# Two of four weight matrices turned inside the first row instead of in setup

## The chip, the cores and the metric

The kernel runs on one core of a Trainium2 chip. The metric is the device time of one launch in microseconds, as the median of several runs. A profile of one execution shows what each engine did: TensorE (PE), VectorE (DVE), ScalarE (ACT), GpSimd (POOL) and the queue of SyncE (SP), which here only issues transfers.

## The reference

What is computed, cut to its core, for x and ctx_1024 of 16 rows x 256 tokens x 512 channels, 16 heads of 32 and 8 experts:

```python
Q, K, V = proj(_layernorm(x), wq), proj(ctx, wk), proj(ctx, wv)      # proj(x, w, b) = x @ w.T + b
attn = softmax(where(causal, Q @ K.T * scale, -inf))                 # per head
x = x + tanh(g_xattn) * ((attn @ V) @ wo_w.T + wo_b)
scores = softmax(_layernorm(x) @ Wr)                                 # per expert the 1024 best tokens
x = x + tanh(g_ffn) * scatter_add(G * (gelu(X_in @ W1 + b1) @ W2 + b2))
```

Each projection needs its weights transposed (`w.T`). Everything is in float32; the kernel gets this precision from TensorE by splitting each operand into a high and a low half and adding three products.

## The kernel before

The program has three phases, each a block in which every engine has its own instruction list; a barrier of all engines stands between blocks. `attention_phase` makes x after attention and the router's scores, `selection_phase` picks tokens, `expert_phase` runs the experts. The change touches only `attention_phase` and the block that it begins with, `weights_setup`.

`weights_setup` loads the four weight matrices (1 MB each, as four quarters of 128 x 512) in the order wq, wk, wv, wo, and behind them x and ctx of row 0. GpSimd makes the identity and the mask and issues the small loads. For each matrix TensorE turns 16 blocks of 128 x 128 into PSUM banks (line 860), ScalarE copies each bank as the high half (`w_hi`, line 839), and VectorE subtracts it to get the low half (`w_lo`, line 847). Tanh of the gates and the scaling of the bias bo by it (lines 835 and 828) are also in setup.

The attention block then takes steps i from -1 to 16. Step i prepares the next row ("P"), attends to row i ("A") and finishes row i - 1 ("U"). A table, FILLS, lays projections and transposes between the heads. Step -1 has no heads, only the preparation of row 0, in the table's order: CT0, CT1 (ctx transposed), XT0, K0, XT1, Q0, V0, K1, V1. CT and XT are transposes (line 707), K0, K1 and Q0 project two blocks of 128 channels each, V0 and V1 project the values of 128 tokens each (all line 685). ScalarE turns the results of K0, Q0 and K1 into `qk` and `KT_hi` or `QT_hi` (lines 435 and 445), VectorE makes `KT_lo` and `QT_lo` (537) and evacuates V0 and V1 (544). SP then copies K and Q into stacked form with 12 transfers each (line 303). Behind V1, VectorE takes the LayerNorm statistics of row 1 (`ln1`, lines 511 and 516), then masks the scores of head 0 (line 490). TensorE computes the scores of heads 0 and 1 (lines 648 and 649) once the stacked K and Q are there, and turns head 0's exponentials (line 658). Each engine works strictly in the order of its list; semaphores order the engines against each other.

The banks in PSUM are: two for scores (S), two for turned exponentials (PT), two for attention output (O), two for the projections (W). The names `rows`, `xn2T` and `x1` are SBUF buffers of the steps that finish a row.

## Time and profile before

| | us |
|---|---|
| median of 3 runs | 2293.15 (2292.25 to 2300.0) |
| the profiled execution | 2289.92 |
| its span, first to last instruction | 2288.2 |
| TensorE busy in the span | 2164.9 (95%) |
| VectorE, ScalarE, GpSimd busy | 1413.6, 1241.9, 408.6 |

The profiled execution's time is 1.7 us above its span, for what lies around the first and last instruction. Rows of the trace name engine, line of the kernel, operation, what is written and read, and in brackets the idle time ahead of it and what ended it. The granted clock is the TensorE clock that the chip allowed, as a share of 2.4 GHz: it has the levels 1.00 and 0.50.

### The profile page before, as it was taken

To read this page: it belongs to the slowest core of one execution; us is meant where nothing else is said; L and a number is where in the kernel's file an instruction comes from. 1 tells how busy PE (TensorE), PEld (TensorE's weight loads), DVE (VectorE), ACT (ScalarE), POOL (GpSimd) and SP (SyncE) were. 2 spreads that over 40 slices of the span, in tenths; PEclk is the share of its full clock that TensorE was granted. 3 is DMA by queue.
4 is the path that set the end of the run, shared out by engine and by line. 5 is a ranking of instruction groups with operands and counts; after the bars stand their busy time and mean duration, and the time that the engine had idled before them with its cause. 6 is when DMAs were issued, how large, how long until landed. Compare 5 with 4: busy or idle time off the path is not lost. (4 is left out here: it accounts for less than half of the span.)

```text
span 2288.2 us, 37444 instructions
## 1 busy us (share of the span) xinstructions
PE 2164.9 (95%) x12327; PEld 1874.0 (82%) x12327; DVE 1413.6 (62%) x3437; ACT 1241.9 (54%) x2349; POOL 408.6 (18%) x375
## 2 busy tenths in 40 slices
PE   5999999999999961999999999999999999999997
PEld 5999999999999851788888888888888788788886
DVE  3455545555455456757767757757757757757654
ACT  3566666665666522546546546546546546546543
POOL 1122332223322121002012102102102102102102
PEclk8899999999999975999999999999999999999999
DMA  4345434454444311134334334334334324324314
GB/s 152 93 115 144 119 111 121 118 143 119 113 119 118 98 66 47 60 97 118 82 102 125 74 102 125 79 97 125 84 93 125 90 87 125 93 88 120 97 52 97
DMA packets 147729, 236.27 MB, mean 103 GB/s; under 512 B 21312, under 2 KB 54224, under 8 KB 147536
## 3 DMA queue, kind: packets, MB, share of 16 engines
q1 hardware_dynamic: 132880, 199.50, 29.4%
q0 software_dynamic: 14656, 34.37, 7.9%
q8 instruction: 100, 1.64, 0.3%
q14 instruction: 93, 0.76, 0.1%
HBM read 149.77 MB, written 33.69 MB: 80 GB/s over the span
## 5 line engine op out<-in xcount | busy, mean ns | idle before, releaser
L1779 PE MATMUL bank<-w_hi,h_hi 128*128 128x512 f32 x1024 | 401.5, 392 | 2.8 <-DVE w_lo L1550 2.8
L1779 PE MATMUL bank<-w_hi,h_lo 128*128 128x512 f32 x1024 | 398.7, 389 | 0.0
L1779 PE MATMUL bank<-w_lo,h_hi 128*128 128x512 f32 x1024 | 398.6, 389 | 0.0
L1769 PE MATMUL bank<-x_hi,w_hi 128*128 128x512 f32 x896 | 355.1, 396 | 13.1 <-DVE x_lo L1489 7.8
L1769 PE MATMUL bank<-x_hi,w_lo 128*128 128x512 f32 x896 | 349.9, 391 | 0.0
L1769 PE MATMUL bank<-x_lo,w_hi 128*128 128x512 f32 x896 | 349.7, 390 | 0.0
L490 DVE CUSTOM_DVE_ANT_0 E<-bank,mask 128x128 f32<-128x128 f32 (+1 forms) x512 | 162.1, 354 | 214.2 <-PE bank L649 212.3
L464 ACT ACTIVATE ET<-bank 128x384 f32<-128x384 f32 x256 | 124.2, 485 | 201.5 <-PE bank L658 201.3
L1779 PEld LDWEIGHTS bank<-w_hi,h_hi 128*128 128x128 f32 x1024 | 192.3, 188 | 44.3 <-DVE h_lo L1558 4.0
L1779 PEld LDWEIGHTS bank<-w_hi,h_lo 128*128 128x128 f32 x1024 | 192.2, 188 | 40.1
L1779 PEld LDWEIGHTS bank<-w_lo,h_hi 128*128 128x128 f32 x1024 | 192.4, 188 | 38.9
L1769 PEld LDWEIGHTS bank<-x_hi,w_hi 128*128 128x128 f32 x896 | 168.6, 188 | 55.8 <-DVE x_lo L1489 8.2
L1240 POOL DMA_INDIRECT out_x<-y,picks_out x64 | 112.3, 1755 | 540.5 <-DVE y L1590 509.1
L1769 PEld LDWEIGHTS bank<-x_hi,w_lo 128*128 128x128 f32 x896 | 168.6, 188 | 36.1
L1769 PEld LDWEIGHTS bank<-x_lo,w_hi 128*128 128x128 f32 x896 | 168.8, 188 | 33.6
L1550 DVE TENSOR_TENSOR w_lo<-w_raw,w_hi 128x512 fp32r<-128x512 f32 x256 | 175.3, 685 | 17.7 <-ACT w_hi L1316 17.4
L1316 ACT ACTIVATE w_hi<-w_raw 128x512 fp32r<-128x512 f32 x256 | 158.5, 619 | 9.8 <-DMA w_raw<-in_L_ffn_W 9.6
L1350 ACT ACTIVATE h_second<-h_second,b 128x512 f32<-128x512 f32 x128 | 92.6, 723 | 123.7 <-DVE h_second L1582 123.7
L1327 ACT ACTIVATE h_hi<-h_second 128x512 fp32r<-128x512 f32 x128 | 80.9, 632 | 102.8 <-issue 75.7
L658 PE MATMUL bank<-ident,E 128*128 128x128 f32 x768 | 131.1, 280 | 5.8 <-ACT E L409 5.6
L1558 DVE TENSOR_TENSOR h_lo<-h_second,h_hi 128x512 fp32r<-128x512 f32 x128 | 88.9, 694 | 75.7 <-ACT h_hi L1327 74.1
L408 ACT ACTIVATE E<-E,least 128x128 f32<-128x128 f32 x256 | 102.3, 400 | 51.2 <-DVE least L490 47.6
(234 smaller groups left out, 4646.2 us busy)
## 6 DMA issues: line engine op xcount, KB each, us to landing
w_raw<-in_L_ffn_W SPq DMA_DIRECT2D x256, 256.0 KB, 2.7
w_raw<-in_L_ffn_W SPq DMA_DIRECT2D x64, 512.0 KB, 5.0
K_stacked<-KT_hi SPq DMA_DIRECT2D x256, 64.0 KB, 2.5
Q_stacked<-QT_hi SPq DMA_DIRECT2D x256, 64.0 KB, 2.0
token_rows<-rows SPq DMA_DIRECT2D x16, 520.0 KB, 3.0
xin<-in_x SPq DMA_DIRECT2D x16, 512.0 KB, 4.1
cin<-in_ctx SPq DMA_DIRECT2D x16, 512.0 KB, 4.8
K_stacked<-KT_lo SPq DMA_DIRECT2D x128, 64.0 KB, 2.4
```

The costliest lines, as they stand in the source:

```text
L408: act.activation(E[e][:, 0:P], E[e][:, 0:P], ACT.Exp, bias=least[e][:, 0:1], scale=-1.0)
L464: act.activation(ET[n % 2][:], PT[n % 2][:, 0:3 * P], ACT.Copy).then_inc(et_done, 1)
L490: ins = dve.tensor_tensor_reduce(out=E[e][:, lo:hi], in0=S[e][:, lo:hi], in1=mask[:, (1 - t) * P:2 * P], scale=-SCALE, scalar=-MASKED, op0 ...
L658: ins = pe.transpose(PT[n % 2][:, k * P:(k + 1) * P], E[n % 2][:, k * P:(k + 1) * P], ident[:])
L1240: pool.indirect_dma_start(out=out_rows, out_offset=bass.IndirectOffsetOnAxis(ap=picks_out[th][:, t:t + 1], axis=0), in_=y[:, t, :], in_off ...
L1316: act.activation(w2_hi[s % RING][:], raw2[s % 2][:], ACT.Copy).then_inc(w2_hi_done, 1)
L1327: act.activation(h_hi[s % RING][:], src[:] if s < HB else src, ACT.Copy).then_inc(h_hi_done, 1)
L1350: act.activation(tile, tile, ACT.Gelu, bias=b1[:, bass.ds(e, 1), m]).then_inc(h_done, 1)
L1550: dve.tensor_tensor(w2_lo[s % RING][:], raw2[s % 2][:], w2_hi[s % RING][:].bitcast(F32), ALU.subtract).then_inc(w2_ready, 1)
L1558: dve.tensor_tensor(h_lo[s % RING][:], src, h_hi[s % RING][:].bitcast(F32), ALU.subtract).then_inc(h_ready, 1)
L1769: ins = pe.matmul(ACC[at][:, :], l[:, k, :], r[:, x, k, :], start=(at in OPEN and i == 0), stop=(i == 5), skip_group_check=True)
L1779: return pe.matmul((R, Q)[th][t][:, :], x[s % RING][:, cols], w[s % RING][:, :], start=(m == 0 and n == 0), stop=(m == HB - 1 and n == 2))
```

## The change

Setup's block turns and splits wk and wq only, in this order. SP issues wk, ctx of row 0, wq, x of row 0, and then wv and wo, which land not in buffers of their own but in `rows`, `xn2T` and `x1`, idle until row 0 is finished. wv is turned by TensorE just ahead of V0 and wo just ahead of V1, into the four banks O and PT; ScalarE and VectorE split them at the same places of their lists. V0 waits for all of wv's split, the first turning of exponentials for wo's. Tanh moves to the end of step -1 on ScalarE, and the scaling of bo behind row 1's normalisation on GpSimd. Each engine waits for the small loads at the head of the attention block. The two gates are now loaded ahead of the two wide biases.

```diff
-        def load_first(sp):
-
-            sp.dma_start(xin[0][:], x_v[0]).then_inc(x_in[0], 16)
-            sp.dma_start(cin[0][:], c_v[0]).then_inc(c_in[0], 16)
-
-        const_ready = sem("const_ready")
-        weights_setup(nc, a, const_ready, ident, mask, half, bq, bk, bv, bo, wr, tanh_g, w_hi, w_lo, names, psum,
-                      load_first, sem)
-
         x1 = [sb(f"x1{p}", [P, TPB, D]) for p in range(2)]
+        rows = [sb(f"rows{p}", [P, TPB, ROW]) for p in range(2)]
+        xn2T = sb("xn2T", [P, TPB, KB, P])
+
+        def load_first(sp, what):
+
+            to, src, semaphore = {"x": (xin, x_v, x_in), "ctx": (cin, c_v, c_in)}[what]
+            sp.dma_start(to[0][:], src[0]).then_inc(semaphore[0], 16)
+
+
+
+        raw_late = {"wv": [rows[c // TPB][:, c % TPB, 0:D] for c in range(KB)],
+                    "wo": [xn2T[:, c].rearrange("p k s -> p (k s)") for c in range(TPB)] +
+                          [x1[1][:, t, :] for t in range(TPB)]}
+        small_in, gate_ready, bo_ready = sem("small_in"), sem("gate_ready"), sem("bo_ready")
+        w_in = {n: sem(n + "_in") for n in names}
+        w_turned, w_hi_done, w_lo_done = map(sem, ("w_turned", "w_hi_done", "w_lo_done"))
+        SMALL = 16 * 7
...
+        LATE_NAMES = ("wv", "wo")
+        late_banks = [*O, *PT]
+
+        def late_block(name, k):
+
+            return 2 * KB + LATE_NAMES.index(name) * KB + k
...
+                if i == 0:
+                    pool.wait_ge(gate_ready, 1)
+                    pool.wait_ge(small_in, SMALL)
+                    pool.tensor_scalar(bo[:], bo[:], tanh_g[:, 0:1], None, ALU.mult).then_inc(bo_ready, 1)
+                    pool.wait_ge(bo_ready, 1)
...
+            def split_high(name):
+
+                for k in range(KB):
+                    act.wait_ge(w_turned, late_block(name, k) + 1)
+                    act.activation(w_hi[name][:, k, :], late_banks[k][:, :], ACT.Copy).then_inc(w_hi_done, 1)
+
+            act.wait_ge(small_in, SMALL)
...
+                        if at_start(i) and what in ("V0", "V1"):
+                            split_high("wv" if what == "V0" else "wo")
...
+                    act.activation(tanh_g[:], tanh_g[:], ACT.Tanh).then_inc(gate_ready, 1)
...
+                    if i == 1 and t == 0:
+                        dve.wait_ge(gate_ready, 1)
...
+            def split_low(name):
+
+                for k in range(KB):
+                    dve.wait_ge(w_hi_done, late_block(name, k) + 1)
+                    dve.tensor_tensor(w_lo[name][:, k, :], late_banks[k][:, :], w_hi[name][:, k, :].bitcast(F32),
+                                      ALU.subtract).then_inc(w_lo_done, 1)
+
+            dve.wait_ge(small_in, SMALL)
...
+                            if at_start(i) and what in ("V0", "V1"):
+                                split_low("wv" if what == "V0" else "wo")
...
+            def turn_weights(name):
+
+                pe.wait_ge(w_in[name], 16 * KB)
+                for k in range(KB):
+                    f = late_block(name, k)
+                    if name == "wo":
+                        pe.wait_ge(w_lo_done, f - KB + 1)
+                    for c in range(KB):
+                        ins = pe.transpose(late_banks[k][:, c * P:(c + 1) * P], raw_late[name][c][:, k * P:(k + 1) * P],
+                                           ident[:])
+                    ins.then_inc(w_turned, 1)
+
+            pe.wait_ge(small_in, SMALL)
...
+                        if i == 0 and n == 0:
+                            pe.wait_ge(w_lo_done, 4 * KB)
...
+                        if at_start(i) and what in ("V0", "V1") and not part:
+                            turn_weights("wv" if what == "V0" else "wo")
+                        if at_start(i) and what == "V0" and not part:
+                            pe.wait_ge(w_lo_done, 3 * KB)
...
+        names = ("wk", "wq")
...
-            for n in names:
+            for n, what in zip(names, ("ctx", "x")):
                 src = a[f"L0_xattn_{n}_w"].rearrange("(f p) d -> p f d", p=P)
                 for f in range(KB):
                     sp.dma_start(raw[n][:, f], src[:, f]).then_inc(w_in[n], 16)
-            load_first(sp)
+                load_first(sp, what)
+            for n, blocks in raw_late.items():
+                src = a[f"L0_xattn_{n}_w"].rearrange("(f p) d -> p f d", p=P)
+                for f in range(KB):
+                    sp.dma_start(blocks[f], src[:, f]).then_inc(w_in[n], 16)
...
+                pool.dma_start(bk[:], a["L0_xattn_wk_b"].rearrange("(f p) -> p f", p=P)).then_inc(small_in, 16)
                 pool.dma_start(bq[:], a["L0_xattn_wq_b"].rearrange("(f p) -> p f", p=P)).then_inc(small_in, 16)
-                pool.dma_start(bk[:], a["L0_xattn_wk_b"].rearrange("(f p) -> p f", p=P)).then_inc(small_in, 16)
                 pool.dma_start(wr[:], a["L0_ffn_Wr"].rearrange("(k p) e -> p k e", p=P)).then_inc(small_in, 16)
+            pool.dma_start(tanh_g[:, 0:1], a["g_xattn"].partition_broadcast(P)).then_inc(small_in, 16)
+            pool.dma_start(tanh_g[:, 1:2], a["g_ffn"].partition_broadcast(P)).then_inc(small_in, 16)
             pool.dma_start(bv[:], a["L0_xattn_wv_b"].partition_broadcast(P)).then_inc(small_in, 16)
-            pool.dma_start(bo_raw[:], a["L0_xattn_wo_b"].partition_broadcast(P)).then_inc(small_in, 16)
-            pool.dma_start(gates[:, 0:1], a["g_xattn"].partition_broadcast(P)).then_inc(small_in, 16)
-            pool.dma_start(gates[:, 1:2], a["g_ffn"].partition_broadcast(P)).then_inc(small_in, 16)
-            pool.wait_ge(small_in, 16 * small)
-            pool.wait_ge(gate_ready, 1)
-            pool.tensor_scalar(bo[:], bo_raw[:], tanh_g[:, 0:1], None, ALU.mult).then_inc(bo_ready, 1)
...
-                if n == len(names) - 1:
-                    act.wait_ge(small_in, 16 * small)
-                    act.activation(tanh_g[:], gates[:], ACT.Tanh).then_inc(gate_ready, 1)
...
-                    if f >= len(W):
-                        pe.wait_ge(w_lo_done, f - len(W) + 1)
```

On TensorE, in step -1 around V0, before (behind Q0's last product stands V0's first):

```order
L685 MATMUL bank<-xnT_hi,wq_lo 128x256
L685 MATMUL bank<-wv_hi,cT_hi 128x512
L685 MATMUL bank<-wv_lo,cT_hi 128x512
L685 MATMUL bank<-wv_hi,cT_lo 128x512
L685 MATMUL bank<-wv_hi,cT_hi 128x512
```

and in the changed kernel:

```order
L730 MATMUL bank<-xnT_hi,wq_lo 128x256
L808 MATMUL bank<-ident,rows 128x128 x16
L730 MATMUL bank<-wv_hi,cT_hi 128x512
L730 MATMUL bank<-wv_lo,cT_hi 128x512
L730 MATMUL bank<-wv_hi,cT_lo 128x512
```

The 16 transposes of wv, which lies in `rows`, stand between Q0 and V0; those of wo stand likewise between K1 and V1.

On VectorE, from the first transposed context of step -1 to the first masked scores (line 490), before:

```order
L530 TENSOR_TENSOR cT_lo<-bank,cT_hi 128x512 x2
L530 TENSOR_TENSOR xnT_lo<-bank,xnT_hi 128x512
L537 TENSOR_TENSOR KT_lo<-qk,KT_hi 128x512
L530 TENSOR_TENSOR xnT_lo<-bank,xnT_hi 128x512
L537 TENSOR_TENSOR QT_lo<-qk,QT_hi 128x512
L544 TENSOR_TENSOR V<-bank,bv 128x16x32
L537 TENSOR_TENSOR KT_lo<-qk,KT_hi 128x512
L544 TENSOR_TENSOR V<-bank,bv 128x16x32
L511 BN_STATS stats<-xin 128x6 x2
L516 BN_AGGR mv<-stats 128x2 x2
L490 ISA E,least<-bank,mask 128x128
```

and from the low half of Q0 on in the changed kernel (line 522 masks the scores there):

```order
L569 TENSOR_TENSOR QT_lo<-qk,QT_hi 128x512
L628 TENSOR_TENSOR wv_lo<-bank,wv_hi 128x512 x4
L576 TENSOR_TENSOR V<-bank,bv 128x16x32
L569 TENSOR_TENSOR KT_lo<-qk,KT_hi 128x512
L628 TENSOR_TENSOR wo_lo<-bank,wo_hi 128x512 x4
L576 TENSOR_TENSOR V<-bank,bv 128x16x32
L543 BN_STATS stats<-xin 128x6 x2
L548 BN_AGGR mv<-stats 128x2 x2
L522 ISA E,least<-bank,mask 128x128
```

The splits of wv and wo stand ahead of the evacuations of V0 and V1, and all of it ahead of the statistics of row 1 and the first masking.

On SP, setup's loads before:

```order
L804 DMA wq_raw<-in_L_xattn_wq_w 128x512 x4
L804 DMA wk_raw<-in_L_xattn_wk_w 128x512 x4
L804 DMA wv_raw<-in_L_xattn_wv_w 128x512 x4
L804 DMA wo_raw<-in_L_xattn_wo_w 128x512 x4
L181 DMA xin<-in_x 128x2x512
L182 DMA cin<-in_ctx 128x2x512
```

and in the changed kernel:

```order
L865 DMA wk_raw<-in_L_xattn_wk_w 128x512 x4
L186 DMA cin<-in_ctx 128x2x512
L865 DMA wq_raw<-in_L_xattn_wq_w 128x512 x4
L186 DMA xin<-in_x 128x2x512
L870 DMA rows<-in_L_xattn_wv_w 128x512 x4
L870 DMA xn2T<-in_L_xattn_wo_w 128x512 x2
L870 DMA x<-in_L_xattn_wo_w 128x512 x2
```

The same bytes are issued; the two matrices that setup turns stand at places 1 and 3, and the inputs ahead of the other two.

## Rows read from the trace of the kernel before

**Rows 1.** The page's head: span and instructions.

```profile
span 2288.2 us, 37444 instructions
```

**Rows 2.** Stretches: start:end, length, busy us (instructions) by engine, granted clock, DMA share, GB/s.

```profile
0.00:25.70 25.70, 10.94 (x64) 10.10 (x64) 10.40 (x16) 10.17 (x18) 7.51 (x17) 0.93 0.64 225
25.70:57.30 31.60, 20.68 (x116) 18.65 (x116) 11.13 (x29) 7.38 (x15) 3.52 (x5) 0.81 0.34 92
...
102.90:700.00 597.10, 595.05 (x4609) 565.28 (x4610) 319.36 (x1259) 372.20 (x878) 160.66 (x144) 1.00 0.44 121
```

**Rows 3.** Timeline of setup: start, duration, engine, instructions merged, idle time before.

```profile
7.41 3.65 PE L860 MATMUL bank<-ident,wq_raw 128*128 128x128 f32 x16 [7.41 <-DMA wq_raw<-in_L_xattn_wq_w]
...
11.58 1.97 PE L860 MATMUL bank<-ident,wk_raw 128*128 128x128 f32 x16 [0.52 <-DMA wk_raw<-in_L_xattn_wk_w]
...
12.27 2.06 ACT L839 ACTIVATE wk_hi<-bank 128x512 fp32r<-128x512 f32 x4 [0.58 <-PE bank L860]
12.90 2.48 DVE L847 TENSOR_TENSOR wk_lo<-bank,wk_hi 128x512 fp32r<-128x512 f32 x4 [0.49 <-ACT wk_hi L839]
...
18.12 3.58 PE L860 MATMUL bank<-ident,wv_raw 128*128 128x128 f32 x16 [4.57 <-DMA wv_raw<-in_L_xattn_wv_w]
...
21.61 1.45 DVE L847 TENSOR_TENSOR wv_lo<-bank,wv_hi 128x512 fp32r<-128x512 f32 x2 [0.17 <-ACT wv_hi L839]
...
22.97 2.47 DVE L847 TENSOR_TENSOR wo_lo<-bank,wo_hi 128x512 fp32r<-128x512 f32 x4
...
25.76 1.07 PE L707 MATMUL bank<-ident,cin 128*128 128x128 f32 x8 [2.32 <-PEq L788]
```

**Rows 4.** Loads: issues and us to landing, for wv's quarters and the last small load.

```profile
L804 SPq DMA_DIRECT2D wv_raw<-in_L_xattn_wv_w x4: 481/687/1136, 4.8 to 7.5; - x4
...
DMA to landing us min/median/max: 8.3/8.5/10.6
...
6.00 0.89 SPq L804 DMA_DIRECT2D wv_raw<-in_L_xattn_wv_w  x1
...
wv_raw<-in_L_xattn_wv_w SPq DMA_DIRECT2D x1, 256.0 KB, 8.4
...
6.30 0.58 POOL L825 DMA_DIRECT2D gates<-in_g_ffn  x1
...
gates<-in_g_ffn POOLq DMA_DIRECT2D x1, 0.5 KB, 9.6
```

**Rows 5.** Timeline of step -1 and the first head, by engine.

```profile
39.06 0.55 PE L685 MATMUL bank<-xnT_hi,wq_hi 128*128 128x256 f32 x1 [2.57 <-DVE xnT_lo L530]
...
43.29 0.40 PE L685 MATMUL bank<-wv_hi,cT_hi 128*128 128x512 f32 x1
...
44.42 0.63 ACT L445 ACTIVATE QT_hi<-qk 128x512 fp32r<-128x512 f32 x1
...
48.91 0.40 PE L685 MATMUL bank<-wv_hi,cT_hi 128*128 128x512 f32 x1
...
50.04 0.63 ACT L445 ACTIVATE KT_hi<-qk 128x512 fp32r<-128x512 f32 x1
...
51.85 0.69 DVE L544 TENSOR_TENSOR V<-bank,bv 128x512 f32<-128x512 f32 x1 [0.46 <-PE bank L685]
...
53.91 0.25 DVE L516 BATCH_NORM_AGGREGATE mv<-stats 128x2 f32<-128x6 f32 x2 [0.17 <-DVE stats L511]
...
55.13 0.33 PE L648 MATMUL bank<-K_stacked,Q_stacked 96*128 96x128 f32 x1 [3.31 <-DMA Q_stacked<-QT_lo]
...
55.82 0.29 DVE L490 CUSTOM_DVE_ANT_0 E<-bank,mask 128x128 f32<-128x128 f32 x1 [1.66 <-PE bank L649]
...
57.35 0.90 PE L658 MATMUL bank<-ident,E 128*128 128x128 f32 x3 [1.40 <-ACT E L409]
```

**Rows 6.** Stretches at the low clock: columns as in rows 2.

```profile
39.00:41.90 2.90, 2.84 (x13) 2.87 (x14) 0.00 (x0) 0.00 (x0) 0.00 (x0) 0.50 0.38 90
79.50:93.00 13.50, 13.50 (x58) 12.92 (x59) 4.70 (x24) 5.34 (x14) 7.42 (x5) 0.50 0.52 136
```

More of the change, by code:

```diff
@@ L177, in attention_phase @@
         c_v = a["ctx_1024"].rearrange("b (t p) d -> b p t d", p=P)
-        def load_first(sp):
-            sp.dma_start(xin[0][:], x_v[0]).then_inc(x_in[0], 16)
-            sp.dma_start(cin[0][:], c_v[0]).then_inc(c_in[0], 16)
-        const_ready = sem("const_ready")
-        weights_setup(nc, a, const_ready, ident, mask, half, bq, bk, bv, bo, wr, tanh_g, w_hi, w_lo, names, psum,
-                      load_first, sem)
-        x1 = [sb(f"x1{p}", [P, TPB, D]) for p in range(2)]
+        x1 = [sb(f"x1{p}", [P, TPB, D]) for p in range(2)]
+        rows = [sb(f"rows{p}", [P, TPB, ROW]) for p in range(2)]
[10 more added lines that the diff above has]
+        SMALL = 16 * 7
+        weights_setup(nc, a, ident, mask, half, bq, bk, bv, bo, wr, tanh_g, w_hi, w_lo, raw_late, psum, load_first,
+                      small_in, w_in, w_turned, w_hi_done, w_lo_done, sem)
         xn = sb("xn", [P, TPB, D])
@@ L205, in attention_phase @@
         rsum = sb("rsum", [P, TPB * HPB])
-        rows = [sb(f"rows{p}", [P, TPB, ROW]) for p in range(2)]
-        xn2T = sb("xn2T", [P, TPB, KB, P])
         stats1 = sb("stats1", [P, TPB, 6])
@@ L781, in attention_phase, with weights_setup @@
         return stored
-def weights_setup(nc, a, const_ready, ident, mask, half, bq, bk, bv, bo, wr, tanh_g, w_hi, w_lo, names, W, load_first,
-                  sem):
+def weights_setup(nc, a, ident, mask, half, bq, bk, bv, bo, wr, tanh_g, w_hi, w_lo, raw_late, W, load_first,
+                  small_in, w_in, w_turned, w_hi_done, w_lo_done, sem):
     ctx = ExitStack()
     with ctx:
+        names = ("wk", "wq")
         raw = {n: ctx.enter_context(nc.sbuf_tensor(n + "_raw", [P, KB, D], F32)) for n in names}
-        gates = ctx.enter_context(nc.sbuf_tensor("gates", [P, 2], F32))
-        bo_raw = ctx.enter_context(nc.sbuf_tensor("bo_raw", [P, D], F32))
-        w_in = {n: sem(n + "_in") for n in names}
-        small_in, cleared, ident_ready = map(sem, ("small_in", "cleared", "ident_ready"))
-        gate_ready, bo_ready = sem("gate_ready"), sem("bo_ready")
-        w_turned, w_hi_done, w_lo_done = map(sem, ("w_turned", "w_hi_done", "w_lo_done"))
+        cleared, ident_ready, const_ready = map(sem, ("cleared", "ident_ready", "const_ready"))
         block = ctx.enter_context(nc.Block())
-        small = 7
         @block.sync
         def _(sp):
-            for n in names:
+            for n, what in zip(names, ("ctx", "x")):
                 src = a[f"L0_xattn_{n}_w"].rearrange("(f p) d -> p f d", p=P)
@@ L818, in _ @@
             with nc.allow_non_contiguous_dma(reason="512 words of each bias"):
+                pool.dma_start(bk[:], a["L0_xattn_wk_b"].rearrange("(f p) -> p f", p=P)).then_inc(small_in, 16)
                 pool.dma_start(bq[:], a["L0_xattn_wq_b"].rearrange("(f p) -> p f", p=P)).then_inc(small_in, 16)
[L820 removed]
                 pool.dma_start(wr[:], a["L0_ffn_Wr"].rearrange("(k p) e -> p k e", p=P)).then_inc(small_in, 16)
+            pool.dma_start(tanh_g[:, 0:1], a["g_xattn"].partition_broadcast(P)).then_inc(small_in, 16)
+            pool.dma_start(tanh_g[:, 1:2], a["g_ffn"].partition_broadcast(P)).then_inc(small_in, 16)
             pool.dma_start(bv[:], a["L0_xattn_wv_b"].partition_broadcast(P)).then_inc(small_in, 16)
[L823 to L828 removed]
+            pool.dma_start(bo[:], a["L0_xattn_wo_b"].partition_broadcast(P)).then_inc(small_in, 16)
         @block.scalar
@@ L838, in _ @@
                     act.wait_ge(w_turned, f + 1)
-                    act.activation(w_hi[name][:, k, :], W[f % len(W)][:, :], ACT.Copy).then_inc(w_hi_done, 1)
+                    act.activation(w_hi[name][:, k, :], W[f][:, :], ACT.Copy).then_inc(w_hi_done, 1)
         @block.vector
@@ L846, in _ @@
                     dve.wait_ge(w_hi_done, f + 1)
-                    dve.tensor_tensor(w_lo[name][:, k, :], W[f % len(W)][:, :], w_hi[name][:, k, :].bitcast(F32),
+                    dve.tensor_tensor(w_lo[name][:, k, :], W[f][:, :], w_hi[name][:, k, :].bitcast(F32),
                                       ALU.subtract).then_inc(w_lo_done, 1)
@@ L856, in _ @@
                     f = n * KB + k
-                    if f >= len(W):
-                        pe.wait_ge(w_lo_done, f - len(W) + 1)
                     for c in range(KB):
-                        ins = pe.transpose(W[f % len(W)][:, c * P:(c + 1) * P],
+                        ins = pe.transpose(W[f][:, c * P:(c + 1) * P],
                                            raw[name][:, c, k * P:(k + 1) * P], ident[:])
```

## The prediction

> **What bounds the kernel now.** I read the stretches first. In the span of 2288.20 us [rows 1] TensorE is busy for 595.05 of the 597.10 us from 102.90 to 700.00, but only for 10.94 of the first 25.70 us and 20.68 of the next 31.60 [rows 2]. The steady part is bound by TensorE, and nothing in it is touched. The change works in the first two stretches, where TensorE waits for loads, for ScalarE's and VectorE's split of turned weights, for the first row's projections and for the stacking DMAs. What counts is when the first head's scores are masked (VectorE, 55.82) and turned (TensorE, 57.35) [rows 5]; behind that point one chain of heads runs, and a shift there moves the end by as much, unless the clock goes another way.
>
> Setup runs thus [rows 3]: wq's turning starts when its weights land, 7.41, and at the first pace takes 3.65 us. wk lands at 11.5, and its turning and splitting take from 11.58 to 15.38 (12.90 and 2.48), 3.80 us. TensorE then waits for wv until 18.12. wv's last split ends at 23.06 (21.61 and 1.45), 4.94 us after its start: the turning alone took 3.58 us for the 16 transposes that cost wk 1.97. wo's last split ends at 25.44 (22.97 and 2.47). The next stage starts on TensorE at 25.76, so the handover takes 0.32 us.
>
> **What is removed: half of setup.** Setup now ends with the split of its second set, wq. SP's queue issues four quarters of wk, ctx (as large as two quarters), four quarters of wq, x, then wv and wo. wq's last quarter is thus the 10th of its size in the queue; before, the 10th was wv's second, issued at 6.00 and landed 8.4 us later, at 14.4 [rows 4]. Its neighbours limit this: the 8th (wk's last) was there at 11.5, the 12th (wv's last) was issued at 7.5 and landed after 10.6 us, at 18.1 [rows 3, 4]. I take 14.4. TensorE has then waited since 11.06, some 3.3 us; the nearest row is the one at 18.12, where the turning after a wait of 4.57 us went at nearly half pace, so I take wv's 4.94 us: 14.4 + 4.94 + 0.32 = 19.66, a **gain of 6.1 us** against 25.76. Bounds: with wk's 3.80 us it is 7.2; with the 12th quarter's 18.1 it is 2.4; with wq there as soon as TensorE is free (then wk's pattern, 15.38 + 0.32 = 15.7) it is 10.1.
>
> x comes right behind wq, in the places of the 11th and 12th quarter, at 18.1 at the latest, and ctx ahead of it: both are there at 19.66. The slowest small load landed 9.6 us after 6.30 [rows 4], near 15.9, so the new waits on the small loads at the head of each engine's row work cost nothing; gates now go ahead of the two wide biases and all of them keep some 3 us in hand. SP issues as many bytes as before and its last issue of setup lies at 13.5, ahead of 19.66. x and ctx of row 1, issued behind wv and wo, are wanted only by the second LayerNorm, over 30 us later.
>
> **What is kept.** From the first transposes of ctx to the end of Q0 (25.76 to 43.29) instructions and waits are the same, and the weights of wv are long there. This shifts as a block.
>
> **What is added before V0.** All times here are on the clock of the kernel before, with Q0's end at 43.29. TensorE turns wv (1.9 us), but ScalarE is occupied: it must first finish Q0's QT_hi, at 45.05 (44.42 and 0.63) [rows 5]. From the first high half to the last low half of four blocks is 3.11 us (wk, 12.27 to 15.38) [rows 3]: 48.16. V0 waits for all four, so it starts **4.9 us late**, and TensorE stands idle for about 3.0 of them. The stacking of K and Q is not delayed: SP's queue depends on KT and QT, which come ahead of the split on ScalarE and VectorE. TensorE waited for its last DMA until 55.13 and then started the first scores [rows 5].
>
> **What is added before V1.** V0 and K1 together take 5.62 us (43.29 to 48.91), now to 53.8. Turning wo takes 1.9 us as wk's did, to 55.7 (no wait: its banks were freed by wv's split), V1 some 2.8 us (48.91 to its evacuation at 51.85, less a latency), to 58.5. Beside that: ScalarE ended KT_hi of K1 at 50.67 (50.04 and 0.63), 1.76 us after K1, now 55.56; wo's split adds 3.11, to 58.67. VectorE then evacuates V1 and does row 1's LayerNorm statistics ahead of the first masking; that was 51.85 to 54.16 (53.91 and 0.25), 2.31 us, with 1.66 us of slack before 55.82. Now it ends at 61.0 and the scores have been there since 59: the masking starts at 61.0 and not 55.82, **5.2 us late**. So the cover that hid V1 and the LayerNorm, TensorE's wait for the stacking until 55.13, is used up, and a piece of VectorE work that was hidden becomes the last one.
>
> **The clock in these gaps.** After 2.57 us without a matmul, ahead of 39.06 [rows 5], the granted clock from 39.00 to 41.90 was 0.50, which is 1.2 of 2.4 GHz [rows 6]; after that the mean over 25.70 to 57.30, 0.81, needs long parts at full clock [rows 2]. The idle 3.0 us ahead of V0 are longer, so I expect 1.2 GHz again at V0's start; those 2.9 us at half speed cost 1.4 against full speed, and a longer wait may cost a little more: I take 1.7 us, between 0 and 2.4 (all of V0 at half speed). Sum: 5.2 + 1.7 = **6.9 us lost**.
>
> Tanh, two columns wide, moves behind wo's split, where ScalarE then waits for the masking. The scaling of bo, on GpSimd, moves behind row 1's normalisation, whose result is wanted by TensorE some 5 us later than it is ready. VectorE's one new wait for the gate finds it long set. These I cost at nothing.
>
> **Sum.** 6.9 - 6.1 = +0.8 us. The profiled execution took 2289.92 us, 1.7 over its span [rows 1]; it becomes 2290.7. The median of the runs, 2293.15, lies 3.2 above that execution, so I forecast 2294.0. Without the low clock at either place the sum is 5.2 - 7.2 = -2.0.
>
> **Rivals.**
> (A) Weights land early. If what held the later weights back was not the bytes ahead of them, wq is there at 11.06 and the gain is 10.1: net -3.2, **2290.0**. For it: the 10th quarter is only 3.4 us from that point. Against: the 8th was there only at 11.5. The Trainium skill, "DMA: Bandwidth & Descriptors", section "Anatomy of one DMA", gives about 2.0 us plus bytes over 436 GB/s; by that, as an estimate, ten quarters of 256 KB are there some 8 us after 0.8, and this rival holds. The trace disagrees: eight of them took until 11.5.
>
> (B) Slower: the clock stays low. In 79.50 to 93.00 TensorE was busy all of the 13.50 us and the clock was still 0.50 [rows 6]. If the 3.0 us ahead of V0 start such a stretch, V0, K1, wo's turning and V1 take 11.2 + 3.6 + 5.1 us instead of 10.3 and the masking starts at 70.4: 14.6 late, net +8.5, **2301.7**. It decides at V0's end: if the clock is still 0.50 there, this is it; with wq as late as 18.1 it gives 2305. Against: the stretch from 39.06 was over after some 3 us, about V0's length.
>
> The skill's page "TensorE: Matmul & The Clock Gate", section "What's actually happening", says that sustained busy time brings the array back to full speed. By that rule alone B could not be; the stretch from 79.50 disagrees.
>
> (C) The later low stretch goes. If the new phase of the work avoids the fall ahead of those 13.50 us, up to half of them, 6.75 us, comes back: net -6, **2287.2**. Nothing in the profile says that it would, and as little that no new one comes.
>
> **How the numbers follow.** Forecast 0.58, A 0.12, B 0.14, C 0.12, something else 0.04. The range goes from just below C, 2286.5, to B, 2301.5. A measurement tells about 0.5% from no change, 11.5 us: 2281.7 to 2304.6. No case reaches the lower bound (0.03 for what I don't see); B with a late wq reaches the upper (0.05). So faster 0.03, same 0.92, slower 0.05.
>
> **What would show it.** TensorE's first transposes of ctx near 19.7, with the wait for wq's DMA ending near 14.4; V0's first matmul 4.9 us behind Q0's last; the granted clock 0.50 there and 1.00 by K1; after V1 no wait for a stacking DMA, but one on VectorE's statistics, and the first turning of a head near 58.2 in the new trace. Wrong would be: wq before 12 (A), V0 less than 4 us behind Q0, or scores still held by the stacking.

## The result and the profile after

| | before | changed |
|---|---|---|
| median of 20 runs, us | 2291.98 (2286.51 to 2300.0) | 2298.39 (2290.87 to 2302.67) |
| ratio of the two, 95% interval | | 1.0024 (1.0015 to 1.0033) |
| the profiled execution | 2289.92 | 2290.87 |
| mean granted clock | 0.972 (the profiled execution) | 0.970 (all 20) |

The changed kernel is 5.5 us slower by the ratio, with 3.4 to 7.6 as the interval. That is inside the 0.5% that was called no change, and four to nine times the 0.8 us that the sum gave. The profiled execution is the fastest of the changed kernel's 20, so its trace shows where the work now stands, but not the whole loss. Two more profiles of the same kernel (`a_again`, `a_third`, below) show the rest.

The head of the page, against [rows 1]:

```profile
span 2289.1 us, 37448 instructions
```

Stretches of the changed kernel, with the columns of [rows 2]: setup, the preparation of row 0 up to the first turning of exponentials, V0, a later stretch at the low clock, and the steady part.

```profile
0.00:21.70 21.70, 7.21 (x32) 6.58 (x33) 5.62 (x11) 6.06 (x9) 5.93 (x16) 0.84 0.76 265
21.70:57.10 35.40, 22.75 (x148) 20.81 (x148) 15.70 (x37) 11.36 (x24) 1.94 (x4) 0.90 0.34 92
42.70:48.00 5.30, 5.30 (x33) 4.76 (x34) 0.69 (x1) 0.00 (x0) 0.00 (x0) 1.00 0.42 105
79.00:95.50 16.50, 16.50 (x68) 15.34 (x67) 4.55 (x23) 5.88 (x15) 7.42 (x5) 0.50 0.43 108
103.00:700.00 597.00, 595.24 (x4595) 564.14 (x4594) 318.12 (x1254) 371.45 (x876) 160.84 (x144) 1.00 0.43 120
```

Setup ends at 21.70 instead of 25.70, but the next stretch is 35.40 us long instead of 31.60. The steady part is as before, 595.24 busy of 597.00: the buffers that now hold raw weights first cost the rows nothing.

Timeline of setup, as in [rows 3], then one issue on SP's queue and that DMA's time to landing, as in [rows 4]:

```profile
6.99 3.53 PE L917 MATMUL bank<-ident,wk_raw 128*128 128x128 f32 x16 [6.99 <-DMA wk_raw<-in_L_xattn_wk_w]
...
16.20 3.68 PE L917 MATMUL bank<-ident,wq_raw 128*128 128x128 f32 x16 [5.68 <-DMA wq_raw<-in_L_xattn_wq_w]
...
21.70 1.07 PE L752 MATMUL bank<-ident,cin 128*128 128x128 f32 x8 [1.82 <-PEq L854]
...
5.10 1.75 SPq L865 DMA_DIRECT2D wq_raw<-in_L_xattn_wq_w  x1
...
wq_raw<-in_L_xattn_wq_w SPq DMA_DIRECT2D x1, 256.0 KB, 11.1
```

wq's last quarter is issued at 5.10 and is there 11.1 us later, at 16.2, where the forecast had 14.4. TensorE idles for 5.68 us, then turns wq in 3.68 us, the slow pace that was assumed. The first transposes of ctx come at 21.70, so setup gave 4.1 us and not 6.1. (Over all profiles of the two kernels it is less: 25.76 and 24.70 before, 21.70, 21.99 and 21.87 now, 3.4 us between the means.)

The transfers pause just there: the same 2 us of both kernels, columns of [rows 2], first of the kernel before, then of the changed one.

```profile
9.00:11.00 2.00, 2.00 (x10) 1.65 (x8) 1.52 (x3) 1.32 (x3) 0.00 (x0) 1.00 0.91 344
```

```profile
9.00:11.00 2.00, 1.52 (x8) 1.24 (x6) 1.68 (x3) 1.60 (x3) 0.00 (x0) 1.00 0.35 118
```

344 GB/s have become 118; before and after that the changed kernel moves 222 and 322. Every profile of the kernels below that start with wk's load has this pause (117 to 167 GB/s from 9 to 11 us), and both profiles of the kernel before have not (344 and 330). What makes it was not tried.

Timeline of row 0's preparation and the first head, against [rows 5]:

```profile
37.77 1.91 PE L808 MATMUL bank<-ident,rows 128*128 128x128 f32 x16
...
39.44 2.04 ACT L483 ACTIVATE wv_hi<-bank 128x512 fp32r<-128x512 f32 x4
...
40.17 2.48 DVE L628 TENSOR_TENSOR wv_lo<-bank,wv_hi 128x512 fp32r<-128x512 f32 x4
...
42.70 0.50 PE L730 MATMUL bank<-wv_hi,cT_hi 128*128 128x512 f32 x1 [3.02 <-DVE wv_lo L628]
...
50.88 2.47 DVE L628 TENSOR_TENSOR wo_lo<-bank,wo_hi 128x512 fp32r<-128x512 f32 x4
...
53.00 0.22 PE L693 MATMUL bank<-K_stacked,Q_stacked 96*128 96x128 f32 x1
...
53.27 0.68 DVE L576 TENSOR_TENSOR V<-bank,bv 128x512 f32<-128x512 f32 x1
...
53.87 1.27 DVE L543 BATCH_NORM_STATS2 stats<-xin 128x6 f32<-128x512 f32 x2
...
55.32 0.25 DVE L548 BATCH_NORM_AGGREGATE mv<-stats 128x2 f32<-128x6 f32 x2 [0.17 <-DVE stats L543]
...
55.53 0.29 DVE L522 CUSTOM_DVE_ANT_0 E<-bank,mask 128x128 f32<-128x128 f32 x1
...
57.15 0.52 PE L703 MATMUL bank<-ident,E 128*128 128x128 f32 x3 [3.52 <-ACT E L430]
```

Q0 now ends at 37.77. V0 starts 4.93 us behind that, of which TensorE is idle for 3.02, held by the last low half of wv. The scores at 53.00 carry no wait in brackets: the stacking DMAs, for which TensorE waited 3.31 us before [rows 5], are there. VectorE runs without a pause from wo's split over V1's evacuation and the statistics to the masking at 55.53, and TensorE then waits 3.52 us for the exponentials instead of 1.40. From Q0's end to the masking it is 17.76 us (55.53 - 37.77), before 12.53 (55.82 - 43.29): 5.23 us more, against 5.2 forecast.

One thing did not stay as it was. From the first transposes of ctx to V0's old place, the end of Q0, it was 17.53 us (43.29 - 25.76) and is now 16.07 (37.77 - 21.70): the low clock that the kernel before had from 39.00 on did not come here. That luck hides 1.5 us. With V0 at full clock as well, it is why the turning lies at 57.15, ahead of the 58.2 that was expected, although wq was late.

The clock is the part that this profile does not show typically. At V0 it was 1.00 here, and 0.50 was expected.

### The profile page after: what moved, and what is told of

Same layout as the page of the kernel before. It is cut to its first block and busy times, and to the rows that moved or that the text cites. A ratio compares the mean times of both kernels' runs of the same rounds, so it can differ in the third digit from the quotient of the medians.

```text
span 2289.1 us, 37448 instructions
## 1 busy us (share of the span) xinstructions
PE 2163.5 (95%) x12327; PEld 1871.0 (82%) x12327; DVE 1414.1 (62%) x3437; ACT 1242.9 (54%) x2349; POOL 409.3 (18%) x375
## 5 line engine op out<-in xcount | busy, mean ns | idle before, releaser
L1607 DVE TENSOR_TENSOR w_lo<-w_raw,w_hi 128x512 fp32r<-128x512 f32 x256 | 175.3, 685 | 17.6 <-ACT w_hi L1373 17.3
L1373 ACT ACTIVATE w_hi<-w_raw 128x512 fp32r<-128x512 f32 x256 | 158.5, 619 | 10.5 <-DMA w_raw<-in_L_ffn_W 10.1
```

The lines of the kernel that those rows point to most:

```text
L1373: act.activation(w2_hi[s % RING][:], raw2[s % 2][:], ACT.Copy).then_inc(w2_hi_done, 1)
L1607: dve.tensor_tensor(w2_lo[s % RING][:], raw2[s % 2][:], w2_hi[s % RING][:].bitcast(F32), ALU.subtract).then_inc(w2_ready, 1)
```

## The experiments

Kernels of one group ran on one chip beside the same runs of the kernel before, and ratios go by these: b_again, a_again, keep and early on one chip; keep2, swap, order and best on a second, where the changed kernel itself did not run; a_third, keep_v0, keep_turn and best2 on a third. "Turning" is the start of head 0's first turning of exponentials in row 0, from the span's start. A row's period is the time from that turning to the next row's; in the rows behind row 1 it is 47.8 us, save where one more stretch at the low clock falls. Six of the 14 profiles, of both kernels, have one there, and a row or two of 48.2 to 50.2 us with it.

### Is it the kernel or the run: both kernels again, without an edit

Kernel before, `b_again`:

> The kernel before, unchanged, as the measure of noise and for its clock. In the profile of before the mean granted clock was 0.972, in that of the changed kernel 0.973, but the other executions of the changed kernel lie mostly at 0.966 to 0.970 and 5 to 10 us higher. Theory T1 (the two new waits of TensorE often bring the low clock): before stays at 2292 +- 2 us with a mean clock of 0.971 to 0.974 in nearly all executions. Rival T2 (a low clock that comes and goes whatever the kernel): clocks from 0.966 to 0.974 here too, and a ratio of 1.000.

Changed kernel, `a_again`:

> The changed kernel again. T1: 2296 to 2300 us, and a profile with a clock below 0.972 shows 0.50 at V0's start or at the first turning of exponentials, where the profile of after showed 1.00. T2: the extra low clock lies in places that the change does not touch. First turning of head 0 at 57 us if the clock stays, 59 to 62 if it falls ahead of V0.

Changed kernel beside the last three experiments, `a_third`:

> The changed kernel on the same chip as the three that follow. The run keep2 filled both new waits and cost no time at the first turning (57.1 us), and its median fell to that of the kernel before (2293.1 against 2293.3), but it ran on another chip than the changed kernel's 2298.5. T1: 2297 to 2300 here too, row 0 (first turning to that of row 1) 49.5 to 51 us. If the chip made the difference, within 1.5 us of the kernel before.

| | median | before, same chip | ratio (95%) | mean clock | profiled execution | turning | row 0, row 1 |
|---|---|---|---|---|---|---|---|
| kernel before, first profile | 2291.98 | | | 0.972 (this execution) | 2289.92 | 57.4 | 48.8, 47.7 |
| b_again | 2291.65 | 2292.72 | 0.9998 (0.9986 to 1.0009) | 0.972 | 2300.56 | 56.3 | 50.7, 50.6 |
| changed, first profile | 2298.39 | 2291.98 | 1.0024 (1.0015 to 1.0033) | 0.970 | 2290.87 | 57.2 | 49.5, 49.4 |
| a_again | 2298.54 | 2292.72 | 1.0028 (1.0015 to 1.0041) | 0.969 | 2303.11 | 58.6 | 50.6, 50.6 |
| a_third | 2298.91 | 2291.14 | 1.0038 (1.0023 to 1.0052) | 0.969 | 2295.70 | 61.0 | 50.6, 49.4 |

The difference between the kernels is real, 0.24 to 0.38% in three comparisons. But single executions of one kernel lie further apart than the kernels do, and they follow the mean clock: over the executions of the kernel before, the time falls by about 1.3 us for each 0.001 of clock. The changed kernel has 0.0023 less of it over all its executions whose clock is known (0.9695 over 39 against 0.9718 over 103). The ranges overlap: a single execution of the kernel before has 0.965 to 0.976, so the low clock comes and goes in both, as the rival of this experiment said, and only the mean tells them apart. Three stretches of `a_again`, with the columns of [rows 2]: V0, the first turning, and one far into the rows.

```profile
42.70:46.00 3.30, 3.30 (x10) 2.62 (x11) 0.00 (x0) 0.00 (x0) 0.00 (x0) 0.67 0.42 106
57.60:64.00 6.40, 5.43 (x26) 5.47 (x27) 1.73 (x8) 3.40 (x9) 6.09 (x4) 0.50 0.18 45
...
252.20:258.80 6.60, 6.60 (x26) 5.88 (x25) 2.75 (x15) 1.65 (x5) 1.35 (x2) 0.50 0.07 26
```

And of `a_third`, V0 and the first turning:

```profile
46.20:49.40 3.20, 3.20 (x9) 2.52 (x8) 0.00 (x0) 0.00 (x0) 0.00 (x0) 0.50 0.41 104
60.00:66.50 6.50, 5.47 (x27) 5.50 (x27) 1.83 (x10) 3.42 (x9) 6.19 (x4) 0.50 0.18 45
```

So the low clock behind the wait for wv does come, in two of three profiles, and another stands at the first turning, in all three. The waits themselves are the same to 0.01 us: the row ahead of V0 in `a_again`, and of the first turning in `a_third`:

```profile
42.60 0.51 PE L730 MATMUL bank<-wv_hi,cT_hi 128*128 128x512 f32 x1 [3.02 <-DVE wv_lo L628]
```

```profile
61.03 0.88 PE L703 MATMUL bank<-ident,E 128*128 128x128 f32 x3 [3.53 <-ACT E L430]
```

The second of these is not new. The kernel before has it in both of its profiles, from 55.6 to 62.4 and (`b_again`) from 55.3 to 62.1, behind waits of only 1.40 and 1.50 us at the first turning:

```profile
55.60:62.40 6.80, 5.40 (x27) 5.11 (x26) 1.98 (x10) 3.06 (x8) 4.14 (x2) 0.50 0.44 107
```

What the change brought is the stretch at V0. It can be priced: from V0's first matmul to the first scores it is 10.30 us in `after`, where V0 ran at full clock (42.70 to 53.00), and 11.83 and 11.82 in `a_again` and `a_third`, so 1.5 us. `b_again`'s profile, low also for 17 us from 79.2, took 2300.56; it missed what was expected of it, and its median did not.

### Filling the two waits, first try: keep

22 dummy matmuls of the identity ahead of V0's wait and 28 ahead of the first turning, into banks that nobody reads there. The same edit with other numbers makes `keep2`, and one half of it each `keep_v0` and `keep_turn`.

```diff
                         if at_start(i) and what == "V0" and not part:
+                            for _ in range(22):
+                                pe.matmul(S[1][:, 3 * P:4 * P], ident[:], ident[:], start=True, stop=True)
                             pe.wait_ge(w_lo_done, 3 * KB)
...
                             pe.wait_ge(w_lo_done, 4 * KB)
+                            keep_running(KB - 1, 28)
                         turn(i, n)
```

> The changed kernel with 22 small matmuls of the identity ahead of the wait for wv's split and 28 ahead of the first turning of exponentials, so that TensorE is busy in both new waits; results of them are not used. T1: the low clock there is gone, the time falls by 4 to 6 us against the changed kernel, to 2292 to 2294. T2: within 1.5 us of the changed kernel.

Measured: 2298.81, ratio 1.0023 (1.0009 to 1.0037), the time of the changed kernel. From the timeline of `keep`:

```profile
39.08 5.08 PE L841 MATMUL bank<-ident 128*128 128x128 f32 x44
...
54.67 6.46 PE L793 MATMUL bank<-ident 128*128 128x128 f32 x56
...
60.96 0.49 PE L703 MATMUL bank<-ident,E 128*128 128x128 f32 x3
```

The dummies are too many: a float32 matmul of 128 columns, unlike a transpose, is two instructions of 0.115 us each, so 22 take 5.08 us where the wait was 3. The turning comes at 61.0, some 3.8 us later than without them in `after`'s profile. Yet the time is that of the changed kernel, so something was given back, and the clock shows what: its mean over the 12 executions is 0.971 against 0.969 in `a_again` on the same chip, and at V0 and at the first turning there is no stretch at the low clock. At 1.3 us per 0.001 that is some 3 us, about what the overlong fill costs. The time that was expected did not come, but as a test of the theory the run does not speak against it.

### The fill with the right length: keep2, keep_v0, keep_turn

12 ahead of V0 and 14 ahead of the first turning (`keep2`), and each alone.

> As the run named keep, but with 12 and 14 matmuls instead of 22 and 28: there each took twice the time assumed, 5.08 and 6.46 us, so V0 started 1.7 us late and the first turning 3.8 us late (61.0 against 57.2), and the time still stayed that of the changed kernel. T1 (idle TensorE in the two new waits is what costs, by the low clock in row 0): first turning at 57.2 to 57.8, row 0 in 48 us as there (49.5 and 50.6 in the two profiles of the changed kernel), the median 2 to 4 us below the changed kernel's, 2294.5 to 2296.5. T2: 2297 to 2299, and the row periods are those of the changed kernel.

> Only the wait ahead of V0 is filled, with 12 matmuls. T1a (the wait ahead of the first turning does the harm, as the low clock then lies in heads 0 to 2 of row 0): time as the changed kernel's, row 0 at 49.5 to 51. T1b (the wait ahead of V0 does it): 2293 to 2294.

> Only the wait ahead of the first turning is filled, with 14 matmuls. T1a: 2293 to 2295, row 0 at 45 to 48 us. T1b: as the changed kernel. If each wait does half, both lie near 2296.

| | median | before, same chip | ratio (95%) | mean clock | turning | row 0, row 1 |
|---|---|---|---|---|---|---|
| keep2, both | 2293.10 | 2293.32 | 1.0000 (0.9986 to 1.0013) | 0.972 | 57.1 | 45.3, 50.1 |
| keep_v0, 12 ahead of V0 | 2290.54 | 2291.14 | 0.9998 (0.9988 to 1.0008) | 0.973 | 59.8 | 48.7, 49.4 |
| keep_turn, 14 ahead of the turning | 2291.31 | 2291.14 | 1.0005 (0.9993 to 1.0017) | 0.973 | 59.0 | 47.3, 50.5 |

From `keep2`'s timeline, the two fills and the turning behind the second:

```profile
39.62 2.84 PE L841 MATMUL bank<-ident 128*128 128x128 f32 x24
...
53.55 3.32 PE L793 MATMUL bank<-ident 128*128 128x128 f32 x28
...
57.13 0.55 PE L703 MATMUL bank<-ident,E 128*128 128x128 f32 x3 [0.27 <-ACT E L430]
```

The turning is at the same place as in `after` (57.13 against 57.15), with 0.27 us of idle time ahead of it instead of 3.52, and at full pace. No data is there earlier and more work is done, and still each of the three kernels is at the time of the kernel before. Against `a_third` on the same chip (2298.91) that is 8.4 us for `keep_v0` and 7.6 for `keep_turn`. From Q0's end to the masking it is 17.73 us in `keep2`, 17.76 in `keep_v0` and 19.31 in `keep_turn`, against 17.76 in `after`. **So a part of the loss is not late data: the masking is no earlier, and with work laid into either wait the loss is gone, within some 3 us either way.** More came back than the 2 to 4 us expected of both fills, and neither of the ways to share it between the waits came (one wait alone, or half from each): each fill alone brings all, and both together bring no more.

One stretch of `keep_v0` that begins at V0, columns of [rows 2]:

```profile
43.00:56.00 13.00, 12.65 (x87) 11.40 (x85) 6.07 (x11) 4.65 (x11) 0.00 (x0) 1.00 0.34 86
```

With the fill V0, K1, wo's turning and V1 run at full clock. `keep_turn`, where the wait of 3 us ahead of V0 stays, has its V0 at the low clock:

```profile
44.50:47.80 3.30, 3.30 (x11) 2.62 (x10) 0.24 (x1) 0.00 (x0) 0.00 (x0) 0.50 0.40 100
```

All 14 profiles, those further down included, say the same of each place by itself:

- At V0, six profiles keep the wait of 3.0 us; five of them have the low clock there for 3.4 us (not `after`). Eight have no such wait, because it is filled, moved away or was never there; none of them has it.
- At the first turning, ten profiles have a wait of 1.4 to 3.5 us and no fill, and all ten have a low stretch there, of 3.4 or 6.8 us. The four with a fill have none. From the first turning to the third it is 5.5 to 5.6 us with the fill, and 7.0 to 8.3 without it.

A fill thus takes the low clock out of the place where it stands: worth 1.5 us at V0 and 1.5 to 2.8 at the first turning. The second is no repair of what the change did, but a gain that the kernel before could have had too; `keep2`'s row 0 of 45.3 us is shorter than that kernel's 48.8 and 50.7. And neither price reaches the 7.6 to 8.4 us of the medians.

### One piece of VectorE's order: swap

The first masking goes ahead of row 1's LayerNorm statistics.

```diff
                 if at_start(i):
-                    ln1(1, 1, 0)
                     masked_scores(0, 0)
+                    ln1(1, 1, 0)
```

> The changed kernel with the first masking on VectorE ahead of row 1's LayerNorm statistics. If these are the hidden work that became the last (prediction: 1.7 us of the 5.2), the first masking follows V1's evacuation at once and the first turning comes 1.6 to 1.8 us earlier than in the changed kernel, 55.5. If the scores themselves were late, no change. The median falls by 1.7 us or, if a part of the low clock goes with it, up to 4.

Measured: 2292.99, ratio 0.9994 (0.9982 to 1.0007), clock 0.972. From the timeline of `swap`:

```profile
55.25 0.68 DVE L576 TENSOR_TENSOR V<-bank,bv 128x512 f32<-128x512 f32 x1
...
55.85 0.28 DVE L522 CUSTOM_DVE_ANT_0 E<-bank,mask 128x128 f32<-128x128 f32 x1
...
57.47 0.52 PE L703 MATMUL bank<-ident,E 128*128 128x128 f32 x3 [1.85 <-ACT E L430]
```

The masking is now directly behind V1's evacuation, and the wait ahead of the turning falls from 3.52 to 1.85 us: the statistics were indeed the piece that had become the last one, and they are worth 1.7 us there. The time falls by more than the 1.7 to 4 us expected, to that of the kernel before, while both stretches at the low clock (44.6 to 48.0 and 58.3 to 61.7) are there. The turning was expected at 55.5; this profile has 57.47, since its ctx transposes began 0.7 us later (22.39) and its clock was low at V0.

### Turning wv earlier: early

wv is turned and split ahead of Q0 instead of ahead of V0, on all three engines.

```diff
-                        if at_start(i) and what in ("V0", "V1"):
-                            split_high("wv" if what == "V0" else "wo")
+                        if at_start(i) and what in ("Q0", "V1"):
+                            split_high("wv" if what == "Q0" else "wo")
```

(and the same two words for `split_low` and `turn_weights`)

> The changed kernel with wv turned and split ahead of Q0 instead of V0, where TensorE waits 2.57 us for the low half of XT1 and ScalarE and VectorE are idle until Q0 ends. If the 4.9 us between Q0 and V0 are ScalarE's queue and the split, as the prediction said, V0 follows Q0 at once, Q0 starts at most 0.5 us later, and the first masking comes 4.4 to 4.9 us earlier than in the changed kernel (near 51); the new wait of TensorE is gone too, so under T1 the time falls by 7 to 10 us, under T2 by 4 to 5. If instead the stacking transfers held the first scores, less than 3 us.

Measured: 2287.64, ratio 0.9988 (0.9975 to 1.0002), clock 0.973; 10.9 us below the changed kernel on the same chip. Timeline of `early`:

```profile
33.26 1.91 PE L808 MATMUL bank<-ident,rows 128*128 128x128 f32 x16
...
35.99 0.36 PE L730 MATMUL bank<-xnT_hi,wq_hi 128*128 128x256 f32 x1 [0.83 <-DVE xnT_lo L562]
...
51.76 0.33 PE L693 MATMUL bank<-K_stacked,Q_stacked 96*128 96x128 f32 x1 [2.52 <-DMA Q_stacked<-QT_lo]
...
52.45 0.29 DVE L522 CUSTOM_DVE_ANT_0 E<-bank,mask 128x128 f32<-128x128 f32 x1 [0.80 <-PE bank L694]
...
54.08 0.87 PE L703 MATMUL bank<-ident,E 128*128 128x128 f32 x3 [1.59 <-ACT E L430]
```

Q0's own wait, 2.57 us for the normalised x before [rows 5], takes in the 1.91 us of turning, and 0.83 of it is left. The wait ahead of V0 is gone. The turning comes 3.1 us earlier than in `after`, where 4.4 to 4.9 were expected. Of the rest, 1.1 us is wq, which landed later in this profile (17.33 against 16.20): from the first transposes of ctx it is 31.25 us to the turning, against 35.45 in `after`, so 4.2 less. The stacking DMAs are the last again (2.52 us of wait), as in the kernel before, and are the new bound of this part.

### Another order of loads: order

wk, wq, then x and ctx, so that wq is ahead of ctx.

```diff
                 for f in range(KB):
                     sp.dma_start(raw[n][:, f], src[:, f]).then_inc(w_in[n], 16)
-                load_first(sp, what)
+            for what in ("x", "ctx"):
+                load_first(sp, what)
```

> The changed kernel with wk and wq loaded ahead of x and ctx. By place in the queue (wk's last quarter in the kernel before: the 8th, 11.5 and 12.9 us in its two profiles) wq is there at 11.5 to 13 instead of 16.2 and setup ends 3.5 to 5 us earlier, the first transposes of ctx at 17 to 18 instead of 21.7; x and ctx land by 17 to 18. First turning at 53 to 54. If it is not the bytes ahead but a pause of all transfers near 11 that holds wq back, it lands at 14 or later and less than 2 us are gained.

Measured: 2293.23, ratio 0.9999 (0.9986 to 1.0011), clock 0.972. Timeline of `order`:

```profile
13.46 3.68 PE L918 MATMUL bank<-ident,wq_raw 128*128 128x128 f32 x16 [2.66 <-DMA wq_raw<-in_L_xattn_wq_w]
...
18.96 1.94 PE L752 MATMUL bank<-ident,cin 128*128 128x128 f32 x8 [1.82 <-PEq L854]
...
57.73 0.87 PE L703 MATMUL bank<-ident,E 128*128 128x128 f32 x3 [3.52 <-ACT E L430]
```

As the 8th quarter wq is there at 13.46, 2.7 us ahead of the 10th (16.2), and setup ends 2.7 us earlier; 11.5 to 13 and 3.5 to 5 us were expected. The pause of the transfers is here too (127 GB/s from 9 to 11 us), so the place in the queue counts with the pause there, and what the pause costs is not shown. In this profile the turning did not move with setup's end, and 53 to 54 was missed: the clock was 0.50 in parts of Q0 and V0 (32.50 to 35.50 and 42.50 to 45.70), where `after` had 1.00. The median is that of the kernel before, some 5 us below the changed kernel's (on another chip), though only 2.7 us were gained and both waits are unchanged (3.03 and 3.52).

### All three, and with a fill: best, best2

`best` is `early`, `swap` and `order` together. `best2` adds 9 dummies ahead of head 0's scores and 6 ahead of the first turning.

> All three together: wv turned ahead of Q0, the first masking ahead of the statistics, and wk and wq loaded first. The run named early showed that then the stacking transfers hold the first scores again (TensorE waited 2.5 us for the last), so swap should add nothing to it; what remains is the earlier end of setup. First turning at 54.1 less 3.5 to 5, near 50, 7 us earlier than in the kernel before, and a median of 2282 to 2285 against 2292; 2279 if the low clock of row 0 shrinks as in the run named early.

> The run named best (2286.4 us) with 9 matmuls ahead of the first scores, where TensorE waits 2.5 us for the last stacking transfer, and 6 ahead of the first turning, where it waits 1.6 us for the exponential. First turning unchanged near 51; under T1 the low clock from 50.9 to 57.7 of best's profile goes, worth 2 to 3.4 us: 2283 to 2284.5. If the clock in row 0 depends only on the small matmuls of heads 6 to 13, no change.

| | median | before, same chip | ratio (95%) | mean clock | turning |
|---|---|---|---|---|---|
| best | 2286.44 | 2293.32 | 0.9961 (0.9947 to 0.9975) | 0.973 | 51.6 |
| best2 | 2283.31 | 2291.14 | 0.9965 (0.9951 to 0.9979) | 0.974 | 51.0 |

Timeline of `best2`, and below it two stretches, up to the first turning and at the later low clock:

```profile
48.77 0.33 PE L693 MATMUL bank<-K_stacked,Q_stacked 96*128 96x128 f32 x1 [0.51 <-DMA Q_stacked<-QT_lo]
...
51.00 0.55 PE L703 MATMUL bank<-ident,E 128*128 128x128 f32 x3 [0.15 <-ACT E L430]
```

```profile
29.30:51.00 21.70, 20.21 (x149) 18.57 (x147) 10.28 (x20) 9.68 (x21) 0.00 (x0) 1.00 0.34 85
74.00:87.00 13.00, 12.95 (x49) 11.50 (x49) 2.93 (x15) 3.99 (x11) 6.48 (x3) 0.50 0.39 96
```

Both beat both kernels, by 0.35 to 0.39% against the one before. `best` missed its 2282 to 2285 by 1.4 us. The fills of `best2` took the low stretch at the first turning out of its profile (`best` has it from 50.9 to 57.7), but its ratio is no better than `best`'s, so they are not shown to help once the waits are short. The stretch at 0.50 behind row 0's middle is still there.

## Why the prediction was right or wrong

**No change was forecast and came; the size of the small loss was off.** The forecast was +0.8 us; +5.5 (3.4 to 7.6) was measured. Setup's gain was mis-sized, and so was what the clock takes in all; both err to the same side.

- **Setup's gain: 6.1 forecast, 4.1 measured, the first mis-sized term.** The step that failed is wq's landing at 14.4, taken from where the 10th quarter was before; it was 16.2, and 16.1 to 17.3 in all nine profiles with this order of loads. The bounds of 2.4 and 10.1 held. The sum by quarters knew nothing of a pause like the one between 9 and 11 us. The other terms of setup held: the slow pace of turning and the handover (5.50 us from landing to the transposes of ctx, 5.26 forecast), and x, ctx and the small loads in time. `order` shows the position in the queue directly: two quarters further ahead are worth 2.7 us.
- **The block from ctx to Q0's end was taken as unchanged; it is not fixed.** With the same instructions it took 17.5 and 18.0 us in the two profiles before and 16.1, 15.7 and 18.3 in the three of the changed kernel, by where the low clock fell.
- **V0 4.9 us behind Q0, 3.0 of them idle: right** (4.93 and 3.02). `early` removes exactly this wait and gains.
- **Masking 5.2 us late, LayerNorm statistics as the last piece, no wait for stacking: right** (5.23), and `swap` confirms the piece.
- **The low clock: 1.7 forecast, right where it was put and too small in all, the second mis-sized term.** The stretch at V0's start comes in five of the six profiles that keep the wait, and costs 1.5 us. But 5.2 late less 4.1 gained leave 4.4 of the 5.5 us to the clock and what else there is (3.7 with the 3.4 us of setup's gain over all profiles), and V0 explains 1.5. The stretch at the first turning is no part of it, since the kernel before has it as well, nor are the long rows 0 and 1 (50.7 and 50.6 us in `b_again`, 50.6 each in `a_again`). Where the rest lies no profile shows: a profile is one execution, and behind the last turning of exponentials, in code that no edit touches, the 14 profiles alone differ by up to 7 us (1469.0 us to the end in `keep_v0`, 1476.0 in `a_again`).
- **Everything priced at nothing** (tanh, the scaling of bo, the second row's loads, the buffers) showed no wait of its own, and the rows behind row 1 take 47.8 us at full clock in every profile.

Against the mean of the two profiles of the kernel before, the changed kernel's three have the turning 2.1 us later (57.2, 58.6, 61.0 against 57.4, 56.3). Over all executions whose clock is known, the mean time is 5.9 us above that of the kernel before; the mean clock, lower by 0.0023, is worth about 3 of them by the 1.3 us per 0.001, and about 3 are left at the same clock, near the 2.1 us of the traces. The two halves overlap in part, since a low clock ahead of the turning delays it. The lateness is shown by traces, from few profiles that scatter; the price of the clock is a correlation over executions, made plausible by the fills, not measured by itself.

**The rivals.** A (weights early) did not come: wq was later, not earlier. The estimate from the Trainium skill's "DMA: Bandwidth & Descriptors", section "Anatomy of one DMA", that stood beside it, some 8 us, disagrees with this trace too: the tenth quarter took until 16.2. That section's fit is for single transfers issued by GpSimd, and these are a queue of SyncE's. B (the clock stays low from V0 to V1) did not come in its full form: in `a_third` it was 0.50 for some 3.4 us at V0, and in no profile from V0 to V1. C (the later low stretch goes) did not come: every kernel's profile has it, 10 to 17 us long.

**What stays open.** The fills show that a part of the loss is not late data, and the traces show that they remove the low clock at the waits where they stand. They do not show that idle time in just these waits is the cause of the rest. `swap` only shortens the second wait, `order` leaves both as they were (3.03 and 3.52), both keep the low clock at V0, and yet both end at the time of the kernel before, as each fill does. It may be that what counts is where the work stands when the chip lowers the clock, and that any shift of row 0 moves it. No run here separates that from the waits as such: a kernel with row 0 shifted by a delay and nothing else was not run.

## What to carry to other kernels

Price a new wait of TensorE not only by its length: here a wait of 3.0 us brought a stretch at half clock behind it in five of six profiles, 1.5 us more, and work laid into it (real work as in `early`, or dummy matmuls as in `keep_v0`) took that away. Look for such stretches in the kernel before as well, or an old one is taken for new, as the one at the first turning was easily taken here. When work is moved into a gap, ask which other engine's queue it enters (here ScalarE's, behind QT_hi) and which hidden piece becomes the last (here the LayerNorm statistics). And where a difference is a few tenths of a per cent, one profile decides nothing: take the mean clock of all runs beside it.

## What was not expected of the hardware

- **The clock falls in the middle of busy work.** In `a_again` TensorE was busy for all of 252.20 to 258.80 and of the 3.5 us ahead of it, and the clock was 0.50 (the row shown with `a_again`). The same work of the kernel before, the end of row 3 and the beginning of row 4 with as many matmuls recorded, took 3.7 us at full clock instead of 6.6:

```profile
246.40:250.10 3.70, 3.54 (x26) 3.11 (x24) 1.34 (x10) 1.40 (x4) 0.00 (x0) 1.00 0.00 0
```

- **Up after busy time, and down in spite of it.** In `best2` the clock rises inside K0, where TensorE was busy for 4.80 of the 5.00 us from 24.00 to 29.00: one and the same matmul form goes from 0.41 to 0.28 us.

```profile
28.95 0.41 PE L730 MATMUL bank<-cT_hi,wk_hi 128*128 128x256 f32 x1
...
29.47 0.28 PE L730 MATMUL bank<-cT_hi,wk_hi 128*128 128x256 f32 x1
```

The clock stays at 1.00 up to the first turning, and is at 0.50 from 74 to 87 with TensorE busy for 12.95 of 13.00 us. The Trainium skill's page "TensorE: Matmul & The Clock Gate", section "What's actually happening", has sustained activity release the throttle; the rise at 29.3 agrees with it, the 13 us at 0.50 do not.
- **A granted clock of 1.00 at the very start of a profile is not to be trusted.** `best2`'s profile gives 1.00 for everything ahead of 29.3, but wk's and wq's 16 transposes took 3.65 and 3.67 us there, the slow pace (1.97 for wk in [rows 3]), and K0's matmuls the 0.41 above. Go by the time of one matmul there.
- **The same wait does not always end alike.** Eleven profiles have the wait of 2.57 us ahead of Q0; five of them, the kernel before's two among them, have the low clock behind it, and six have not.
- **A float32 matmul with the identity is two instructions**, 0.23 us for 128 columns (5.08 us for 22), so a fill needs half as many as one would think. A transpose is one instruction (16 calls, 16 recorded).
